# A convolution with an attention gate: side taps of 63 columns without padding, and another order of the prologue

## The chip, the core and the metric

The kernel runs on one core of one Trainium2 chip. The metric is the device time of one execution in microseconds (us); less is better. The core's engines work side by side and wait for each other through semaphores: the matrix engine (PE, with its weight loads shown apart as PEld), VectorE (DVE), ScalarE (ACT), GpSimd (POOL) and SyncE (SP), which issues most transfers. Here PE writes its sums to PSUM tiles of 512 float32 values a partition, which are called banks below; its operands lie in SBUF.

## What is computed

x is 8 images of 256 channels and 64 x 64 pixels. It is normalised over groups of 8 channels (`_gn`), and goes through a 3 x 3 convolution whose nine taps are gated by tanh:

```python
yc = relu(einsum('bnhw,mn->bmhw', x, w_c1) + b_c1)     # 256 -> 64 channels
c  = einsum('bmhw,nm->bnhw', yc, w_c2) + b_c2          # 64 -> 256: a gate for each channel
yd = relu(conv3x3(x, w_d1, b_d1))                      # 256 -> 64, 3 x 3
d  = einsum('bmhw,km->bkhw', yd, w_d2) + b_d2          # 64 -> 9: a gate for each tap
attn = 1.0 + tanh(d[:, None] + c[:, :, None])
out  = einsum('bnkhw,onk->bohw', patches(x) * attn, W) # nine taps, 256 -> 256
result = x_before_normalising + out
```

`patches` is x shifted by each tap, with zeros outside of the image.

## The kernel before

**Numbers.** A float32 factor is split in two float16 parts, a high and a low one, and a product is three matmuls: high x high, high x low, low x high. W and the small weights are first scaled by powers of two from their maxima: DVE takes the maximum of each partition (`weight_max`), puts it on a diagonal (`weight_diagonal`), PE multiplies by ones so that every partition gets all of them, and `weight_scale` makes the scales. W's own maximum is `weight_max(4)`: two reductions over 2560 and 2048 values a partition (line 694).

**Tiling.** The 256 channels are two halves h of 128 partitions. An image is four quarters q of 16 rows; a quarter has two halves b, the even and the odd rows: 8 rows of 64 columns, 512 columns, one PSUM bank. A quarter has 18 steps: b = 0, 1 and nine taps each, the centre tap first (`ORDER`). There are 8 x 4 x 18 = 576 steps.

**A step** g goes through all engines. PE makes the scores d + c of one tap (line 1021; in the first step of each half the channel gate anew, line 1017), ACT takes the tanh (line 562), DVE's `gate` makes u = (1 + t) times the shifted x (line 848), ACT's `high` rounds u to float16 `uh` (line 569), DVE's `low` subtracts it, `ul` (line 856), and PE's `outputs` adds W's tap times them to the bank `acc` (line 1068): 2 halves x 3 products x 2 turns, 12 pairs of matmuls of 64 rows by 128. A pair runs side by side in the two halves of the array; it is called a slot here. PE makes the scores four steps ahead of the outputs (`LEAD`). Scores g + 4 lie between the two turns of outputs g. After each half, DVE's `drain` adds `acc` to the image rows in `osb`, and SP stores them.

**The 3 x 3 convolution** for yd works a quarter ahead, on rows mixed into four windows (`row_window` makes their float32 values in `xt`, ACT's `rows_high` and `row_window_low` their parts `xth`, `xtl`): 36 slots of two matmuls of 128 by 64, 18 of them at the start of a quarter and 18 in step 5 (line 1087), in the order half h, tap column k, three products. POOL makes the windows and their low parts, in pieces that it lets go one a step when DVE's `low` is done.

**Padding.** The normalised x (`xn`) and the windows have rows of 66 columns, the outer two zero. A side tap reads 64 of 66 columns, from column 0 or 2. `u`, `uh` and `ul` have 64 columns for every tap. Rows are kept as [row, half, column], so a matmul for one half reads 8 runs of 64 values, 128 apart.

**The prologue**, some 55 us, does the first image's normalisation and the first quarter's convolution, from x itself (`x0h`, `x0l`) and not from windows (`conv_rows`, line 1109). Ahead of it PE runs 16 matmuls whose results nobody reads (`WARM`, line 1172). Behind it come the product of W's diagonal (line 1178), the channel products (line 1133, `channel_slots`), the tap products (line 1143) and the first scores. ACT makes the two hidden halves (lines 588 and 594, `hidden_d`, `hidden_c`) and `tap_bias` (line 600); DVE makes `yd_rest`, `yc_rest` and splits the taps' gates in three parts (`split_taps`, lines 829, 833, 836); SP swaps halves of yc (line 350). W is split tap by tap in the first nine steps, high parts by ACT (`weights_high`, line 555), low ones by DVE (`weights_low`, line 742). The order on each engine is written out by hand; each engine works off its list and waits where the list says so.

Of the kernel before, what the change touches and what calls it, by code (L numbers as in the profile page):

```python
# [38 lines left out]
P = 128  # L39
# [17 lines left out]
WARM = 16  # L57

FIRST_PIECES_AT = 1
# [26 lines left out]
def build(nc, x, w_d1, w_c1, w_out, w_c2, w_d2, vecs, delta, group_avg, eye_in, row_mix, out):  # L86
# [7 lines left out]
    SC = COLS + 2  # L94
    HR = R // 2 + 1
    ROW = H * SC
# [10 lines left out]
    with ExitStack() as ctx:  # L107
# [60 lines left out]
        gn3 = sb("gn3", [P, H])  # L168
        rstd = sb("rstd", [P, H])
# [28 lines left out]
        diag_w = spare2[:, 3 * nR:3 * nR + P]  # L198
# [19 lines left out]
        def rows_part(a):  # L218
            return a[:, 0].rearrange("p w r h c -> p (w r h c)")[:, 0:ROWS0].rearrange(
                "p (a r h c) -> p a r h c", a=2, h=H, c=SC)  # L220

# [47 lines left out]
        gnewton = sem("gnewton")  # L269
        xn_halves = sem("xn_halves")  # L270
# [46 lines left out]
        def flat(a):  # L317
            return a.rearrange("p r h c -> p (r h c)")

# [60 lines left out]
        def row_window(eng, q, c, part):  # L380
# [3 lines left out]
            return eng.tensor_tensor(xt[:, c % XT_SLOTS, part], flat(rows_of(q, first))[:, part],  # L384
                                     flat(rows_of(q, second))[:, part], op)

        def row_window_low(eng, q, c, part):
            w = WINDOWS[c]
            return eng.tensor_tensor(flat(xtl[:, q % 2, w])[:, part], xt[:, c % XT_SLOTS, part],  # L389
                                     flat(xth[:, q % 2, w])[:, part], ALU.subtract)  # L390
# [8 lines left out]
        def inside(q, b):  # L399

            return rows_of(q, 1 + b)[:, :, :, 1:1 + COLS].rearrange("p r h c -> p (r h) c")
# [6 lines left out]
        def _(pool):  # L408
            nc.gpsimd.memset(ghalf[:], -0.5)
            nc.gpsimd.memset(ones, 1.0)  # L410
            nc.gpsimd.memset(xn[:, 0, 0, :, 1:1 + COLS], 0.0)
            nc.gpsimd.memset(xn[:, 1, HR - 1, :, 1:1 + COLS], 0.0)
            for col in (0, SC - 1):
                ins = nc.gpsimd.memset(xn[:, :, :, :, col:col + 1], 0.0)
            ins.then_inc(zeroed, 1)
# [42 lines left out]
            def split_rows(p, q, g, x_low_of=None, root_of=None):  # L458
# [21 lines left out]
                def window(c):  # L480
                    for part in PARTS:
                        at_gate()
                        ins = row_window(nc.gpsimd, q, c, part)
                    ins.then_inc(xt_done, 1)

                def low_part(c):
                    pool.wait_ge(xt_done, WIN * p + c + 1)
                    pool.wait_ge(xth_done, WIN * p + c + 1)
                    for part in PARTS:
                        at_gate()  # L490
                        ins = row_window_low(nc.gpsimd, q, c, part)
# [17 lines left out]
            pool.wait_ge(xtl_done, WIN + 2)  # L509
            for c in (2, 3):  # L510
                row_window(nc.gpsimd, 1, c, WHOLE).then_inc(xt_done, 1)
            for c in (2, 3):
                pool.wait_ge(xt_done, WIN + c + 1)
                pool.wait_ge(xth_done, WIN + c + 1)
                for n, part in enumerate(PARTS):
                    pool.wait_ge(lo_done, FIRST_PIECES_AT + 2 * (c - 2) + n - 1 + LO0)
# [3 lines left out]
            def ahead(i, q):  # L520
# [3 lines left out]
                if q == 1 and i < B - 1:  # L524
                    split_rows(PAIRS * i + q + 2, (q + 2) % PAIRS, at, PAIRS * i + q + 1, i + 1)
                else:
                    split_rows(PAIRS * i + q + 2, (q + 2) % PAIRS, at)
# [13 lines left out]
        def _(act):  # L541
# [23 lines left out]
            def high(g, l):  # L565
# [3 lines left out]
                nc.scalar.activation(flat(uh[:, l % 4]), u[:, l % 2], ACT.Copy).then_inc(hi_done, 1)  # L569

            def rows_high(p, q, c):
                act.wait_ge(xt_done, WIN * p + c + 1)
                nc.scalar.activation(flat(xth[:, q % 2, WINDOWS[c]]), xt[:, c % XT_SLOTS],  # L573
# [31 lines left out]
            nc.scalar.activation(warm[:], vec[:, 0:1], ACT.Tanh)  # L605
            act.wait_ge(wscale_done, 1)
# [682 lines left out]
```

## Time and profile before

| | |
|---|---|
| median of 3 runs | 2090.14 us (2089.23 to 2090.53) |
| the profiled execution | 2088.77 us |
| its span, first to last instruction | 2087.0 us |
| PE busy | 2047.5 us, 98% of the span |
| DVE busy | 1796.8 us, 86% |
| ACT busy | 1594.3 us, 76% |
| POOL busy | 743.9 us, 36% |
| mean granted PE clock | 0.997 of full |

The page gives busy time by engine and the chain of work that ended last. Matmuls are pipelined, so a matmul's own duration in a row (0.38 us for 512 columns) is longer than the distance from its start to the next one's; what a stream of them takes is read from the starts. The windows view gives busy time in stretches that one chooses, with the granted clock (1.00 is 2.4 GHz, 0.50 is 1.2 GHz). The timeline gives start and duration of single instructions or runs of them.

### The profile page before, as it was taken

What the parts mean: (1) busy time and instruction counts of PE and PEld (TensorE: products, weight loads), DVE (VectorE), ACT (ScalarE), POOL (GpSimd) and SP (SyncE); (2) the same over time, 40 slices, a digit from 0 to 9 for tenths busy, and PEclk for the clock granted to TensorE, in tenths of its full rate; (3) what the DMA queues carried; (4) which work ended last, traced back from release to release, by engine and by line L of the source; (5) the groups of instructions that cost most, each with busy time, mean ns of one, the idle gap of its engine ahead of it and who ended that gap; (6) DMA issues with size and microseconds to landing.
All of it is one profiled execution on the core that took longest, in us unless ns stands there. A gap on an engine that the chain in (4) does not pass through costs nothing.

```text
span 2087.0 us, 44799 instructions
## 1 busy us (share of the span) xinstructions
PE 2047.5 (98%) x18246; PEld 869.1 (42%) x18246; DVE 1796.8 (86%) x1855; ACT 1594.3 (76%) x2158; POOL 743.9 (36%) x572
## 2 busy tenths in 40 slices
PE   4999999999999999999999999999999999999999
PEld 2344444444444444444444444444444444444444
DVE  7898889988889888898889988899888998888887
ACT  2878788777877787877787777877777777777776
POOL 3343333343343333433433333333334333334200
PEclk9899999999999999999999999999999999999999
DMA  4211003111031111211112011130111300111101
GB/s 161 102 47 46 27 27 127 41 47 46 7 127 42 47 47 37 96 47 42 46 47 107 26 42 47 47 127 7 47 42 46 127 26 28 42 46 47 46 7 61
DMA packets 33034, 115.81 MB, mean 55 GB/s; under 512 B 3008, under 2 KB 3648, under 8 KB 32576
## 3 DMA queue, kind: packets, MB, share of 16 engines
q1 hardware_dynamic: 32400, 112.83, 15.3%
q8 instruction: 145, 2.38, 0.5%
q14 instruction: 57, 0.47, 0.1%
q10 hardware_dynamic: 432, 0.14, 0.0%
HBM read 71.01 MB, written 33.55 MB: 50 GB/s over the span
## 4 chain that ended last, share of the span: by engine, by line
PE 88%; ACT 5%; DVE 4%; issue 2%; DMA 0%; ACTq 0%; DVEq 0%; SPq 0%
PE acc L1068 64%; PE yp L1087 12%; PE sc L1021 6%; PE sc L1017 2%; ACT t L562 2%; PE yp L1133 1%; PE yp L1068 1%; ACT uh L569 1%; DVE ul L856 1%; ACT xth L573 1%; DVE u L848 1%; PE yp L1143 1%; ACT wstage L588 1%; ACT yd L588 0%; DVE osb L868 0%
## 5 line engine op out<-in xcount | busy, mean ns | idle before, releaser
L562 ACT ACTIVATE t<-sc,vec 128x512 f32<-128x512 f32 x1152 | 715.5, 662 | 408.2 <-PE sc L1021 316.8
L848 DVE SCALAR_TENSOR_TENSOR u<-t,xn 128x1024 f32<-128x1024 f32 x576 | 704.1, 1222 | 250.9 <-ACT t L562 249.9
L1068 PE MATMUL acc<-uh,wh 64*128 64x512 f16 (+1 forms) x4504 | 863.3, 377 | 1.2 <-DVE osb L868 1.2
L1068 PE MATMUL acc<-uh,wl 64*128 64x512 f16 (+1 forms) x4504 | 855.6, 374 | 0.0
L1068 PE MATMUL acc<-ul,wh 64*128 64x512 f16 (+1 forms) x4504 | 855.6, 374 | 0.0
L856 DVE TENSOR_TENSOR ul<-u,uh 128x1024 f16<-128x1024 f32 x576 | 702.1, 1219 | 7.8 <-ACT uh L569 7.8
L569 ACT ACTIVATE uh<-u 128x1024 f16<-128x1024 f32 x576 | 611.8, 1062 | 0.4 <-DVE u L848 0.4
L384 POOL TENSOR_TENSOR xt<-xn 128x528 f32<-128x528 f32 (+1 forms) x242 | 341.9, 1413 | 569.1 <-DVE ul L856 525.5
L389 POOL TENSOR_TENSOR xtl<-xt,xth 128x528 f16<-128x528 f32 x244 | 316.9, 1299 | 506.5 <-DVE ul L856 495.9
L1068 PEld LDWEIGHTS acc<-uh,wh 64*128 64x128 f16 x4504 | 221.8, 94 | 398.8 <-PE acc L1068 153.4
L1068 PEld LDWEIGHTS acc<-uh,wl 64*128 64x128 f16 x4504 | 222.9, 94 | 260.3 <-issue 0.6
L1068 PEld LDWEIGHTS acc<-ul,wh 64*128 64x128 f16 x4504 | 222.8, 94 | 191.4 <-issue 0.4
L1021 PE MATMUL sc<-dpart,dsel 64*128 64x512 bf16 x1152 | 222.3, 378 | 6.0 <-ACT t L562 6.0
L1087 PE MATMUL yp<-xth,wdh 128*64 128x512 f16 x744 | 146.6, 391 | 0.0
L1087 PE MATMUL yp<-xtl,wdh 128*64 128x512 f16 x744 | 144.8, 386 | 0.0
L1087 PE MATMUL yp<-xth,wdl 128*64 128x512 f16 x744 | 144.7, 386 | 0.0
L573 ACT ACTIVATE xth<-xt 128x1056 f16<-128x1056 f32 x124 | 131.6, 1082 | 5.1 <-DVE xt L384 5.1
L868 DVE SCALAR_TENSOR_TENSOR osb<-acc,wdescale,osb 128x512 f32<-128x512 f32 x126 | 88.8, 746 | 13.6 <-PE acc L1068 8.2
L1021 PEld LDWEIGHTS sc<-dpart,dsel 64*128 64x128 bf16 x1152 | 58.7, 94 | 80.0 <-ACT t L562 18.0
L752 DVE BATCH_NORM_STATS2 bnst<-xraw 128x6 f32<-128x512 f32 x128 | 82.0, 682 | 0.0
L811 DVE TENSOR_TENSOR xcl<-xn,xch 128x1024 f16<-128x1024 f32 x48 | 80.3, 1714 | 0.0
L394 POOL TENSOR_TENSOR yc<-wstage,yc 128x512 f16<-128x512 f32 x31 | 37.7, 1216 | 116.0 <-DVE ul L856 70.0
(145 smaller groups left out, 1009.0 us busy)
## 6 DMA issues: line engine op xcount, KB each, us to landing
xraw<-in_x_dram SPq DMA_DIRECT2D x32, 1024.0 KB, 8.7
osb<-in_x_dram SPq DMA_DIRECT2D x32, 1024.0 KB, 5.0
out_dram<-osb SPq DMA_DIRECT2D x31, 1024.0 KB, 4.0
yc<-yc SPq DMA_DIRECT2D x64, 128.0 KB, 2.3
wstage<-in_w_out_dram SPq DMA_DIRECT2D x1, 1280.0 KB, 14.8
osb<-in_w_out_dram SPq DMA_DIRECT2D x1, 1024.0 KB, 16.5
out_dram<-osb SPq DMA_DIRECT2D x2, 512.0 KB, 2.8
uh<-in_w_d_dram SPq DMA_DIRECT2D x1, 576.0 KB, 4.0
```

The source lines that it names most:

```text
L384: return eng.tensor_tensor(xt[:, c % XT_SLOTS, part], flat(rows_of(q, first))[:, part], flat(rows_of(q, second))[:, part], op)
L389: return eng.tensor_tensor(flat(xtl[:, q % 2, w])[:, part], xt[:, c % XT_SLOTS, part], flat(xth[:, q % 2, w])[:, part], ALU.subtract)
L562: nc.scalar.activation(t[:, :, h, :], sc[:, h, :].rearrange("p (r c) -> p r c", c=COLS), ACT.Tanh, bias=vec[:, 2 + h:3 + h]).then_inc(t_do ...
L569: nc.scalar.activation(flat(uh[:, l % 4]), u[:, l % 2], ACT.Copy).then_inc(hi_done, 1)
L573: nc.scalar.activation(flat(xth[:, q % 2, WINDOWS[c]]), xt[:, c % XT_SLOTS], ACT.Copy).then_inc(xth_done, 1)
L752: ins = nc.vector.bn_stats(bnst[:, h, n, :], xraw[:, h, 512 * n:512 * n + 512])
L848: nc.vector.scalar_tensor_tensor(out=u[:, l % 2].rearrange("p (r c) -> p r c", c=COLS), in0=t[:].rearrange("p r h c -> p (r h) c"), scalar ...
L856: nc.vector.tensor_tensor(flat(ul[:, l % 4]), u[:, l % 2], flat(uh[:, l % 4]), ALU.subtract).then_inc(lo_done, 1)
L868: nc.vector.scalar_tensor_tensor(out=rows, in0=sum_of(2 * p + b)[:, m, :].rearrange("p (r c) -> p r c", c=COLS), scalar=wdescale[:, 4:5], ...
L1021: nc.tensor.matmul(sc[:, h, :], dsel[rows, b, k, :], dpart[rows, q % 2, :], start=False, stop=True, skip_group_check=True).then_inc(s_done, 1)
L1068: ins = nc.tensor.matmul(sum_of(n)[:, m, :].rearrange("p (r c) -> p r c", c=COLS)[:, rows], w[part, k, h, m * P:(m + 1) * P], v[part, l % ...
L1087: ins = nc.tensor.matmul(yp[M * half:M * half + M, 0 if pair[0] == 0 else 1, :], (wdh, wdh, wdl)[j][:, c, h, k, :], (xth, xtl, xth)[j][:, ...
```

## The change

Two things are done at once.

*Columns.* `xn`, the windows and `x0h` have rows of 64 columns, and nothing is padded at the sides. A side tap's patch has 63 columns (`cells`, `width`): `gate` writes only them to `u`, close together, and `uh` and `ul` hold each half's 8 x 63 = 504 values in one run (`patches`, `by_half`). A matmul reads this run and writes 8 runs of 63 columns into the bank, whose rows stay at 64. The convolution's side columns do the same with 63 of the 64 columns of a row, and it begins with k = 1, which covers the whole bank.

*Prologue.* ACT makes `x0h` straight from the raw image, scaled by `rstd` with the bias `gbias`, a new small DVE instruction, and also writes three of the four diagonals of the small weights. W's maximum and its diagonal come ahead of the two row windows that DVE makes, POOL's two windows come first (`FIRST_ORDER`), and POOL's low parts wait for the first gate. Two of nine splits of W (`W_FIRST`) come ahead of the first step. The normalisation of the third quarter goes from step 2 to step 0 in the first image. PE runs 16 more unread matmuls ahead of the first scores (`WARM_SCORES`).

```diff
-    SC = COLS + 2
-    ROW = H * SC
+    ROW = H * COLS
-        xn = sb("xn", [P, 2, HR, H, SC])
+        xn = sb("xn", [P, 2, HR, H, COLS])
-        xth = sb("xth", [P, 2, WIN, BR, H, SC], F16)
-        xtl = sb("xtl", [P, 2, WIN, BR, H, SC], F16)
+        xth = sb("xth", [P, 2, WIN, BR, H, COLS], F16)
+        xtl = sb("xtl", [P, 2, WIN, BR, H, COLS], F16)
...
+        def cells(l):
+            dx = ORDER[l % TAPS] % 3
+            return slice(1 if dx == 0 else 0, COLS - 1 if dx == 2 else COLS)
+        def width(l):
+            return cells(l).stop - cells(l).start
+        def patches(a, slot, l):
+            return a[:, slot].rearrange("p r h c -> p (r h c)")[:, 0:H * BR * width(l)]
+        def by_half(a):
+            return a.rearrange("p (h r c) -> p h r c", h=H, r=BR)
+        def gated(l):
+            return u[:, l % 2, 0:H * BR * width(l)].rearrange("p (r h c) -> p h r c", h=H, r=BR)
+        def patch_rows(a, part, l, h, rows):
+            w = width(l)
+            return patches(a, l % 4, l)[part, (h * BR + rows.start) * w:(h * BR + rows.stop) * w]
+        def conv_cells(kx):
+            first, last = (1 if kx == 0 else 0), (COLS - 1 if kx == 2 else COLS)
+            return slice(first, last), slice(first + kx - 1, last + kx - 1)
...
-                nc.scalar.activation(flat(uh[:, l % 4]), u[:, l % 2], ACT.Copy).then_inc(hi_done, 1)
+                nc.scalar.activation(by_half(patches(uh, l % 4, l)), gated(l), ACT.Copy).then_inc(hi_done, 1)
...
+            act.wait_ge(wmax_ready, 1)
+            for n in range(1, 4):
+                ins = nc.scalar.activation(diag[:, n * P:n * P + P], eye, ACT.Copy, scale=wmax[:, n:n + 1])
+            ins.then_inc(wmax_done, 1)
...
+            act.wait_ge(gbias_done, 1)
             for h in range(H):
-                act.wait_ge(xn_halves, h + 1)
-                nc.scalar.activation(x0h[:, :, :, h], xn[:, :, 0:BR + 1, h], ACT.Copy).then_inc(xth_done, WIN // H)
+                nc.scalar.activation(x0h[:, :, 1:BR + 1, h],
+                                     xraw[:, h, COLS:(PR + 1) * COLS].rearrange("p (r a c) -> p a r c", a=2, c=COLS),
+                                     ACT.Identity, bias=gbias[:, h:h + 1], scale=rstd[:, h:h + 1])
...
-                if p == 0 and e + 1 < TAPS:
-                    weights_high(e + 1)
+                if p == 0 and e + W_FIRST < TAPS:
+                    weights_high(e + W_FIRST)
...
             normalise(0, 1, 1)
-
-            dve.wait_ge(xn_done, 2)
+            weight_max(4)
+            weight_diagonal(diag_w, 4).then_inc(wmax_done, 1)
+
+            dve.wait_ge(xt_done, WIN + 2)
             for c in (0, 1):
                 row_window(nc.vector, 1, c, WHOLE).then_inc(xt_done, 1)
-            for c in (0, 1):
-                dve.wait_ge(xt_done, WIN + c + 1)
-                dve.wait_ge(xth_done, WIN + c + 1)
-                row_window_low(nc.vector, 1, c, WHOLE).then_inc(xtl_done, 1)
-            weight_max(4)
+            dve.wait_ge(xt_done, WIN + 3)
+            dve.wait_ge(xth_done, WIN + 3)
+            row_window_low(nc.vector, 1, 0, WHOLE).then_inc(xtl_done, 1)
             yd_rest(0)
-            weight_diagonal(diag_w, 4).then_inc(wmax_done, 1)
+            dve.wait_ge(wred_done, 2)
+            weight_scale(4, 1)
             dve.wait_ge(yc_high, 1)
             yc_rest(nc.vector, 0)
             for part in range(3):
                 split_taps(0, 0, part)
-            dve.wait_ge(wred_done, 2)
-            weight_scale(4, 1)
+            dve.wait_ge(xt_done, WIN + 4)
+            dve.wait_ge(xth_done, WIN + 4)
+            row_window_low(nc.vector, 1, 1, WHOLE).then_inc(xtl_done, 1)
             dve.wait_ge(wscale_done, 2)
+            for k in range(W_FIRST):
+                weights_low(k)
...
-                if q == 0 and e == NORMALISE_AT:
+                if q == 0 and e == (0 if i == 0 else NORMALISE_AT):
                     normalise(i, p + 2, 2)
...
                             ins = nc.tensor.matmul(
-                                sum_of(n)[:, m, :].rearrange("p (r c) -> p r c", c=COLS)[:, rows],
-                                w[part, k, h, m * P:(m + 1) * P], v[part, l % 4, rows, h, :],
+                                sum_of(n)[:, m, :].rearrange("p (r c) -> p r c", c=COLS)[:, rows, cells(l)],
+                                w[part, k, h, m * P:(m + 1) * P], patch_rows(v, part, l, h, rows),
                                 start=first, stop=False, skip_group_check=True)
...
             tap_products(0)
+            for n in range(WARM_SCORES):
+                nc.tensor.matmul(sc[:, 0, 0:warm_w.shape[1]], warm_w[:, 0:P], warm_w, start=True, stop=True)
```

On DVE in the prologue, before, from the second normalisation (`xn<-xraw`) on: `xt` are row windows, `xtl` their low parts, `wpart` the reductions of W, line 703 its diagonal, `yd` and `yc` the low parts of the hidden halves, lines 829 to 836 the split of the taps' gates.

```order
L798 TENSOR_SCALAR xn<-xraw,gmean,rstd 128x2x8x64 x2
L384 TENSOR_TENSOR xt<-xn 128x1056 x2
L389 TENSOR_TENSOR xtl<-xt,xth 128x1056 x2
L694 TENSOR_REDUCE wpart<-wstage 128x1
L694 TENSOR_REDUCE wpart<-osb 128x1
L697 TENSOR_TENSOR wmax<-wpart 128x1
L823 TENSOR_TENSOR yd<-u,yd 128x512
L703 TENSOR_SCALAR u<-uh,wmax 128x128
L394 TENSOR_TENSOR yc<-u,yc 128x512
L829 SCALAR_TENSOR_TENSOR dsb<-dhi,vec,dsb 128x512
```

The same place of DVE's list now (line 753 is W's diagonal; the tile `u` holds one of the two windows):

```order
L848 TENSOR_SCALAR xn<-xraw,gmean,rstd 128x2x8x64 x2
L744 TENSOR_REDUCE wpart<-wstage 128x1
L744 TENSOR_REDUCE wpart<-osb 128x1
L747 TENSOR_TENSOR wmax<-wpart 128x1
L753 TENSOR_SCALAR m<-uh,wmax 128x128
L424 TENSOR_TENSOR xt<-xn 128x1024
L424 TENSOR_TENSOR u<-xn 128x1024
L429 TENSOR_TENSOR xtl<-xt,xth 128x1024
L873 TENSOR_TENSOR yd<-u,yd 128x512
```

W's maximum and diagonal stand ahead of the windows, and one of the two low parts is no longer between the windows and `yd`; it follows the split of the taps' gates.

On PE in the steady part, before, in one output step of a side tap with its scores (line 1021) between the turns:

```order
L1068 MATMUL acc<-uh,wl 128x512 x2
L1021 MATMUL sc<-dpart,dsel 128x512 x2
L1068 MATMUL acc<-uh,wh 128x512 x2
L1068 MATMUL acc<-ul,wh 128x512 x2
L1068 MATMUL acc<-uh,wl 128x512 x2
```

The same on PE now:

```order
L1126 MATMUL acc<-uh,wl 128x8x63 x2
L1079 MATMUL sc<-dpart,dsel 128x512 x2
L1126 MATMUL acc<-uh,wh 128x8x63 x2
L1126 MATMUL acc<-ul,wh 128x8x63 x2
L1126 MATMUL acc<-uh,wl 128x8x63 x2
```

The list is the same, and the output of the side taps is 8 rows of 63 columns.

## Rows read from the trace of the kernel before

**Rows 1.** The page: span, busy time by engine, chain by engine.

```profile
span 2087.0 us, 44799 instructions
PE 2047.5 (98%) x18246; PEld 869.1 (42%) x18246; DVE 1796.8 (86%) x1855; ACT 1594.3 (76%) x2158; POOL 743.9 (36%) x572
...
PE 88%; ACT 5%; DVE 4%; issue 2%; DMA 0%; ACTq 0%; DVEq 0%; SPq 0%
```

**Rows 2.** Windows, one image, one quarter: length, busy PE, PEld, DVE, ACT, POOL.

```profile
179.12:433.33 254.21, 253.81 (x2282) 107.63 (x2280) 221.07 (x226) 198.30 (x269) 96.00 (x73) 1.00 0.16 55
...
369.36:433.33 63.97, 63.97 (x573) 26.80 (x571) 58.24 (x67) 48.92 (x67) 23.02 (x19) 1.00 0.11 38
```

**Rows 3.** PE's waits after 60 us: total us, times, longest.

```profile
PE sc L1021 <- ACT t L562: 4.6, 9, 2.1
```

**Rows 4.** Timeline of PE, first and last of 12 and 6 output slots: start, duration.

```profile
64.92 0.35 PE L1068 MATMUL acc<-uh,wh 64*128 64x448 f16 x2
...
65.86 0.35 PE L1068 MATMUL acc<-uh,wl 64*128 64x448 f16 x2
...
434.19 0.38 PE L1068 MATMUL acc<-uh,wh 64*128 64x512 f16 x2
...
436.57 0.38 PE L1068 MATMUL acc<-uh,wl 64*128 64x512 f16 x2
```

**Rows 5.** Timeline of PE, five of 18 slots of the row convolution.

```profile
444.73 0.38 PE L1087 MATMUL yp<-xtl,wdh 128*64 128x512 f16 x2
...
445.16 0.39 PE L1087 MATMUL yp<-xth,wdh 128*64 128x512 f16 x2
...
445.85 0.39 PE L1087 MATMUL yp<-xth,wdh 128*64 128x512 f16 x2
...
447.88 0.38 PE L1087 MATMUL yp<-xth,wdh 128*64 128x512 f16 x2
...
448.31 0.38 PE L1087 MATMUL yp<-xth,wdl 128*64 128x512 f16 x2
```

**Rows 6.** Timeline of DVE in the prologue: windows, W's maximum, split taps, first gate.

```profile
32.83 2.43 DVE L384 TENSOR_TENSOR xt<-xn 128x1056 f32<-128x1056 f32 x2
...
37.65 2.81 DVE L694 TENSOR_REDUCE wpart<-wstage 128x1 f32<-128x2560 f32 x1
...
40.38 2.28 DVE L694 TENSOR_REDUCE wpart<-osb 128x1 f32<-128x2048 f32 x1
...
43.49 0.28 DVE L703 TENSOR_SCALAR u<-uh,wmax 128x128 f32<-128x128 f32 x1
...
48.48 0.75 DVE L829 SCALAR_TENSOR_TENSOR dsb<-dhi,vec,dsb 128x512 f32<-128x512 bf16 x1 [0.47 <-ACT dhi L600]
...
49.73 1.55 DVE L836 SCALAR_TENSOR_TENSOR dpart<-dhi,vec,dsb 128x512 bf16<-128x512 bf16 x1
...
54.71 1.23 DVE L848 SCALAR_TENSOR_TENSOR u<-t,xn 128x1024 f32<-128x1024 f32 x1 [2.27 <-ACT t L562]
```

**Rows 7.** Timeline of PE in the prologue.

```profile
23.05 5.28 PE L1172 MATMUL sc<-wdh 128*128 128x384 f16 x16
...
39.58 1.04 PE L1109 MATMUL yp<-xtl,wdh 128*64 128x512 f16 x7
...
43.83 0.49 PE L1178 MATMUL acc<-u,uh 128*128 128x128 f32 x2 [3.20 <-DVE u L703]
...
45.73 0.82 PE L1143 MATMUL yp<-yd,wd 128*128 128x512 f16 x3
...
51.43 1.46 PE L1017 MATMUL sc<-yc,wc 64*128 64x512 f16 x6 [4.88 <-DVE dpart L836]
```

**Rows 8.** Timeline of ACT: the first tanh.

```profile
53.33 1.24 ACT L562 ACTIVATE t<-sc,vec 128x512 f32<-128x512 f32 x2 [2.94 <-PE sc L1021]
```

**Rows 9.** Windows around the first scores; the third number from the end is the clock.

```profile
45.00:50.00 5.00, 1.55 (x11) 0.39 (x7) 2.14 (x4) 4.16 (x6) 0.45 (x1) 0.90 0.13 30
50.00:55.00 5.00, 2.17 (x10) 0.63 (x10) 2.56 (x8) 2.06 (x4) 0.74 (x1) 0.50 0.11 23
```

More of the change, by code:

```diff
@@ L410, in _ @@
             nc.gpsimd.memset(ones, 1.0)
[L411 to L415, printed above, removed]
+            nc.gpsimd.memset(xn[:, 0, 0], 0.0)
+            nc.gpsimd.memset(x0h[:, 0, 0], 0.0)
+            nc.gpsimd.memset(xn[:, 1, HR - 1], 0.0).then_inc(zeroed, 1)
             pool.wait_ge(w_loaded[0], 16)
@@ L482, in window @@
                         at_gate()
[L483 removed]
+                        ins = row_window(nc.gpsimd, p, c, part)
                     ins.then_inc(xt_done, 1)
@@ L506, in _ @@
             root(0)
-            pool.wait_ge(xtl_done, WIN + 2)
-            for c in (2, 3):
+            pool.wait_ge(xn_done, 2)
+            for c in FIRST_ORDER[0:2]:
                 row_window(nc.gpsimd, 1, c, WHOLE).then_inc(xt_done, 1)
[L512 to L516, printed above, removed]
+            for n, c in enumerate(FIRST_ORDER[0:2]):
+                pool.wait_ge(xt_done, WIN + n + 1)
+                pool.wait_ge(xth_done, WIN + n + 1)
+                for m, part in enumerate(PARTS):
+                    if n == 0 and m == 0:
+                        pool.wait_ge(u_done, U0 + 1)
+                    else:
+                        pool.wait_ge(lo_done, 2 * n + m + LO0)
                     ins = row_window_low(nc.gpsimd, 1, c, part)
@@ L880, in _ @@
                 link(ins)
-            for n in range(4):
-                ins = weight_diagonal(diag[:, n * P:n * P + P], n)
-            ins.then_inc(wmax_done, 1)
+            dve.sem_inc(wmax_ready, 1)
+            weight_diagonal(diag[:, 0:P], 0).then_inc(wmax_done, 1)
             for c in range(CHUNKS // PAIRS):
@@ L1068, in outputs, with conv_sums @@
                             ins = nc.tensor.matmul(
-                                sum_of(n)[:, m, :].rearrange("p (r c) -> p r c", c=COLS)[:, rows],
-                                w[part, k, h, m * P:(m + 1) * P], v[part, l % 4, rows, h, :],
+                                sum_of(n)[:, m, :].rearrange("p (r c) -> p r c", c=COLS)[:, rows, cells(l)],
+                                w[part, k, h, m * P:(m + 1) * P], patch_rows(v, part, l, h, rows),
                                 start=first, stop=False, skip_group_check=True)
                 ins.then_inc(used if turn == 1 else turned, 1)
-            slots = [(pair, h, k, j) for pair in ((0, 3), (1, 2)) for h in range(H) for k in range(3)
+            slots = [(pair, h, k, j) for pair in ((0, 3), (1, 2)) for h in range(H) for k in (1, 0, 2)
                      for j in range(3)]
+            def conv_sums(half, bank):
+                return yp[M * half:M * half + M, bank, :].rearrange("p (r c) -> p r c", c=COLS)
             def conv_slots(p, q, first, count, root_of=None):
@@ L1085, in conv_slots @@
                         pe.wait_ge(geps_done, root_of + 1)
+                    sums, inside_of = conv_cells(k)
                     for half, c in enumerate(pair):
                         ins = nc.tensor.matmul(
-                            yp[M * half:M * half + M, 0 if pair[0] == 0 else 1, :], (wdh, wdh, wdl)[j][:, c, h, k, :],
-                            (xth, xtl, xth)[j][:, q % 2, c, :, h, k:k + COLS],
-                            start=(h == 0 and k == 0 and j == 0), stop=(h == H - 1 and k == 2 and j == 2))
+                            conv_sums(half, 0 if pair[0] == 0 else 1)[:, :, sums], (wdh, wdh, wdl)[j][:, c, h, k, :],
+                            (xth, xtl, xth)[j][:, q % 2, c, :, h, inside_of],
+                            start=(h == 0 and k == 1 and j == 0), stop=(h == H - 1 and k == 2 and j == 2),
+                            skip_group_check=True)
                     if s == len(slots) - 1:
@@ L1098, in conv_rows @@
                 for h in range(H):
-                    for j, k in [(j, k) for k in range(TAPS) for j in (0, 2)] + [(1, k) for k in range(TAPS)]:
-                        if j == 1 and k == 0:
+                    for j, k in [(j, k) for k in ORDER for j in (0, 2)] + [(1, k) for k in ORDER]:
+                        if j == 1 and k == ORDER[0]:
                             pe.wait_ge(xtl_done, WIN // H * (h + 1))
-                        elif j == 0 and k == 0:
+                        elif j == 0 and k == ORDER[0]:
                             pe.wait_ge(xth_done, WIN // H * (h + 1))
+                        sums, inside_of = conv_cells(k % 3)
                         for half in range(2):
@@ L1129, in channel_slots @@
                         if p == 0:
-                            rows = (x0h, x0l, x0h)[j][:, (1 + half) % 2, (1 + half) // 2:(1 + half) // 2 + BR, h, 1:1 + COLS]
+                            rows = (x0h, x0l, x0h)[j][:, (1 + half) % 2, (1 + half) // 2:(1 + half) // 2 + BR, h]
                         else:
```

96 lines of the change are left out of this document (56 added, 40 removed).

## The prediction

> **What bounds the kernel now.** I read the page first: busy time by engine and the chain that ended last. The matrix engine (PE) is busy 2047.5 of 2087.0 us and PE matmuls are 88% of the chain [rows 1]. Busy PE is not PE at its peak, so I read next how it is used. One image lasts 254.21 us with PE busy for 253.81 of them; in the fullest quarter of an image PE is busy for all 63.97 us, VectorE (DVE) for 58.24 and ScalarE (ACT) for 48.92 [rows 2]. After the first 60 us PE waits for ACT's tanh 4.6 us in all, 2.1 us of it at once [rows 3]. So from about 60 us on PE's own instructions make the time; a change there is worth what a matmul's start moves, and a change ahead of that is worth what the first steps start earlier.
>
> What a matmul takes is the distance between starts. Two run side by side in one "slot" (two 64-row halves, or two 64-column halves). In the outputs of line 1068, eleven slots of 512 columns go from 434.19 to 436.57, 0.216 us each; five of 448 columns go from 64.92 to 65.86, 0.188 each [rows 4]. So a slot is paid by the column: 0.216/512 = 0.42 ns a column, and 8 columns are 3.4 ns.
>
> The row convolution of line 1087 is not paid by the column alone. Its slots run over half h, then tap column k, then three products. The two starts after 444.73 and the two after 447.88 lie 0.215 apart; the twelve slots between 445.16 and 447.88 take 0.227 each, and the three of h=0, k=1 (445.16 to 445.85) 0.230 [rows 5]. All have 512 columns and write one unbroken bank; they differ in where their eight rows of 64 float16 values start. With rows of 66 values, h=0, k=0 and h=1, k=2 start at a multiple of 8 bytes; the others at 2, 4 or 6 bytes past one. So rows that start off 8 bytes cost 11 ns a slot, 14 at the worst: 1.4 to 1.7 ns a row.
>
> **The change part by part.**
>
> *Outputs of the side taps.* Six of the nine taps look one column left or right. They lose the column that is padding: eight rows of 63, 504 columns for 512, read as one unbroken run, written as eight runs of 63 into a bank with rows of 64. There are 576 steps, 384 of them side taps, with 12 slots each: 4608 slots. In 384 of them (first and last row of an image) a row is left out already, and 7 columns go, not 8. The sum is 4224 x 3.4 + 384 x 3.0 ns = 15.4 us, all on the path, as PE is the bound. This takes a broken write to cost nothing. No row shows one: every output so far is one run. The ends are a row of 63 that costs as one of 64 (gain 0), and a penalty for each row like that of [rows 5] (rival below). I take nothing, since reading eight separate rows at an aligned start already costs nothing (0.215 in rows 5 against 0.216 in rows 4), and keep both ends.
>
> *Row convolution.* Rows are now 64 values. k=1 starts aligned and full; k=0 has 63 from an aligned start; k=2 has 63 from 2 bytes past one, and ends on a boundary. I put all at the aligned 0.216. The twelve slow slots of 18 gain 0.011 each, 0.13 us; 31 windows have two runs of 18: 62 x 0.13 = 8.1 us. If 63 columns are paid by the column, 12 slots gain 3.4 ns more: 10.6 us. If the six k=2 slots pay for their start (0.230 x 63/64 = 0.226), 4.4 us are left.
>
> *DVE and ACT.* Their side patches shrink by 16 of 1024 values and are read half by half. In the fullest quarter DVE has 63.97 - 58.24 = 5.7 us free [rows 2] for 36 gate and low instructions, so each may become 0.16 us longer before DVE binds. Costed at nothing. GpSimd's windows shrink by 3%, off the path.
>
> *Prologue.* Before: the last matmul of the first convolution ends at 39.58 + 1.04 = 40.62, and PE stands still until 43.83 [rows 7]. It waits for the diagonal of W's maximum, which DVE writes at 43.49, because DVE makes two row windows and their low parts from 32.83 on and reads W only from 37.65 (2.81 + 2.28 us) [rows 6]. Now W's maximum comes ahead of the windows: it starts at about 32.8 and its diagonal is there at about 38.3, ahead of 40.62. The windows behind it, 2.4 us, and one low part of 1.2 end at about 42, when ACT's first hidden half (two ACT instructions from 40.7) is ready too, so DVE is late for nothing; the second low part goes behind the split of the taps, ahead of the first gate. The channel slots move 3.2 us forward, and with them the second hidden half, the tap bias and the split of the taps, which begins at 48.48 and whose last part ends at 51.28 [rows 6]; the first scores at 51.43 wait for it [rows 7]. So scores start at about 48.2. They run at half clock today: the granted clock was 0.90 of full over 45 to 50 us and 0.50 (1.2 GHz) over 50 to 55 [rows 9], after PE had stood still between its tap products at 45.73 and 51.43 [rows 7]. The 16 new warm matmuls fill 2.6 us of that gap, half of what the first 16 take at half clock (5.28 us [rows 7]). At full clock the scores' 1.9 us (51.43 to the tanh at 53.33 [rows 7, 8]) become 0.95. Together 3.2 + 0.9 = 4.1 us at the first gate, now at 54.71 [rows 6].
>
> Beside that: ACT writes three of the four diagonals, which puts the first scales some 0.15 us later; ACT halves x straight from the raw image 1 us earlier, which is worth nothing, as PE is in its first warm matmuls until 23.05 + 5.28 = 28.33 [rows 7]. The third quarter's normalisation moves from step 2 to step 0, and two of nine splits of W go ahead of the first gate, on engines that would wait there. I carry 4.1 us to the end. Low end 2.2: the 3.2 us less 1 us for scores that still run at half clock. High end 6.2: the 2.1 us wait of [rows 3], behind the normalisation in step 2, goes as well.
>
> **Sum:** 15.4 + 8.1 + 4.1 = 27.6 us. The profiled execution took 2088.77 us with a span of 2087.0, so 2061.2; against the median of 2090.14 it is 2062.5. I forecast 2062 us.
>
> **Rivals.**
> 1. *A row of 63 is written in the time of 64.* Reads in [rows 5] behave so that a row is paid in whole pieces; if writes do too, side outputs stay at 0.216 and their 15.4 us are not there. 2090.1 - 8.1 - 4.1 = 2077.9 us. For it: 63 is odd, and one row in two starts or ends inside a pair. Against it: nothing yet shows a write to matter.
> 2. *Broken writes slow PE: slower than before.* One mechanism: each of eight rows of an output pays on the write side what a misaligned row pays on the read side, 1.7 ns. A slot takes 0.2126 + 0.0134 = 0.226 in place of 0.216, 4224 x 9.9 + 384 x 8.5 ns = 45 us; the convolution's side slots pay as well and its gain falls to about 1. With the prologue: 2090 + 45 - 1 - 4 = 2130 us. It decides from 27.6 us / 36,500 rows = 0.76 ns a row. For it: rows cost on the read side. Against it: only off 8 bytes, and half of the side taps start theirs at a row's first column.
> The Trainium skill (PSUM — Partial Sum Buffer, "Specifications (TRN2)") speaks for this one: cachelines there are "8-byte (any non-contiguous AP slows matmuls significantly)", and the outputs of the side taps become non-contiguous. By that sentence the time would be above 2090; no run here shows such an output.
> 3. *The prologue gives nothing.* DVE's first steps carry W's low parts and the normalisation, and PE waits for tanh there [rows 3] whatever starts earlier. Then 2066 us, inside the forecast's own range.
>
> **How the numbers follow.** Forecast 0.62, rival 1 0.17, rival 2 0.14, rival 3 0.07. The forecast's range: 15.4 + 10.6 + 6.2 = 32.2 down to 2058; rival 1 with the poor ends of the convolution and the prologue (4.4 + 2.2) gives 2083. The range of 2058 to 2082 holds all but rival 2 and edges, 0.83. A measurement here can tell 0.2% (4.2 us) from no change. Faster by more than that: all but rival 2 and little of rival 1, 0.83; within it 0.04; slower 0.13.
>
> **What would show it.** Side output slots 0.2126 apart (0.216 for rival 1, 0.226 for rival 2); all convolution slots near 0.216; an image of 254.21 - 1.92 - 1.04 = 251.2 us; PE without the gap after the first convolution, the granted clock at 1.0 in the first scores, and the first gate near 50.6. Wrong: an image of over 253 us; PE waits for DVE in the fullest quarter; a first gate later than 52.5.

## The result, and the profile after

| | median, us | from – to | runs |
|---|---|---|---|
| before | 2089.52 | 2088.56 – 2090.53 | 7 |
| after | 2082.92 | 2082.19 – 2083.57 | 7 |

The ratio is 0.9967, with a 95% interval of 0.9957 to 0.9976: the changed kernel is 6.6 us faster. The forecast was 2062 with a range of 2058 to 2082, so only a quarter of the expected 27.6 us came, and the time lies 0.9 us above the range.

The page of the changed kernel answers to [rows 1]: PE is still busy for 98% of the span and holds 88% of the chain. The windows answer to [rows 2], with the same columns: an image and its fullest quarter.

```profile
span 2080.4 us, 44832 instructions
PE 2045.4 (98%) x18262; PEld 877.6 (42%) x18262; DVE 1780.5 (86%) x1853; ACT 1589.6 (76%) x2163; POOL 728.1 (35%) x571
...
PE 88%; ACT 6%; DVE 3%; issue 3%; DMA 0%; ACTq 0%; POOL 0%; SPq 0%; DVEq 0%
```

```profile
173.32:427.40 254.08, 253.86 (x2282) 108.66 (x2280) 219.29 (x226) 197.47 (x269) 93.98 (x73) 1.00 0.16 55
363.15:427.40 64.25, 64.25 (x575) 27.25 (x573) 58.09 (x68) 48.84 (x68) 22.80 (x19) 1.00 0.11 38
```

An image takes 254.08 us, where 251.2 was forecast and "over 253" named as the sign of an error. Nearly all of the gain lies ahead of the third quarter. Take a step to begin with its matmul on `dsel`: step 36 begins 5.8 us earlier than before (173.97 for 179.77), step 540 6.9 us (1952.19 for 1959.11).

The timeline of PE shows why (columns: start, duration). First the six slots of a left tap (cells 1 to 63, 504 columns), then the six of a right tap (cells 0 to 62); the first and the last of each. [rows 4] hold such slots of before.

```profile
763.42 0.38 PE L1126 MATMUL acc<-uh,wh 64*128 64x504 f16 x2
...
764.52 0.38 PE L1126 MATMUL acc<-uh,wl 64*128 64x504 f16 x2
...
753.64 0.38 PE L1126 MATMUL acc<-uh,wh 64*128 64x504 f16 x2
...
754.72 0.38 PE L1126 MATMUL acc<-uh,wl 64*128 64x504 f16 x2
```

Five distances make 1.10 us for the left tap, 0.220 each, and 1.08 for the right one, 0.216. The rows have two digits, so the slots are given below as means over every start in the trace (in each group of six, the four distances behind the first one: some 1,300 for each kind of tap).

| slot, us | left tap | right tap | full tap |
|---|---|---|---|
| before | 0.2158 | 0.2158 | 0.2158 |
| after | 0.2192 | 0.2167 | 0.2158 |
| forecast | 0.2126 | 0.2126 | 0.216 |

With 7 rows in place of 8 it is 0.1930 and 0.1900, for 0.1892 before. So the side taps, meant to get 15.4 us shorter, got longer: 2112 x 3.4 + 192 x 3.8 + 2304 x 0.9 ns = 10.0 us by the slots.

The row convolution did what was forecast. Nine of its 18 slots answer to [rows 5]:

```profile
756.81 0.38 PE L1150 MATMUL yp<-xtl,wdh 128*64 128x512 f16 x2
757.03 0.38 PE L1150 MATMUL yp<-xth,wdl 128*64 128x512 f16 x2
757.24 0.38 PE L1150 MATMUL yp<-xth,wdh 128*64 128x504 f16 x2
...
758.54 0.38 PE L1150 MATMUL yp<-xth,wdh 128*64 128x512 f16 x2
```

From 756.81 to 758.54 are eight distances of 0.216, full rows, rows of 63 from a row's start and rows of 63 from 2 bytes past it alike, to the two digits of the rows. The two steps of a quarter that hold a run of 18 went from 7.031 to 6.912 and from 7.049 to 6.947 us; without their side outputs, which got longer, that is 0.125 and 0.128 a run, 62 x 0.126 = 7.8 us.

In the prologue, DVE's timeline answers to [rows 6], PE's to [rows 7], ACT's to [rows 8]:

```profile
32.24 2.81 DVE L744 TENSOR_REDUCE wpart<-wstage 128x1 f32<-128x2560 f32 x1
...
37.47 0.29 DVE L753 TENSOR_SCALAR m<-uh,wmax 128x128 f32<-128x128 f32 x1
...
45.58 0.75 DVE L886 SCALAR_TENSOR_TENSOR dpart<-dhi,vec,dsb 128x512 bf16<-128x512 bf16 x1
...
49.34 1.22 DVE L900 SCALAR_TENSOR_TENSOR u<-t,xn 128x1024 f32<-128x1024 f32 x1 [0.54 <-ACT t L603]
```

```profile
23.07 4.28 PE L1238 MATMUL sc<-wdh 128*128 128x384 f16 x16
...
38.11 1.03 PE L1174 MATMUL yp<-xtl,wdh 128*64 128x504 f16 x7
39.07 0.49 PE L1244 MATMUL acc<-m,uh 128*128 128x128 f32 x2
...
42.83 2.76 PE L1251 MATMUL sc<-wdh 128*128 128x384 f16 x16
46.90 0.82 PE L1075 MATMUL sc<-yc,wc 64*128 64x512 f16 x6 [1.31 <-DMA yc<-yc]
```

```profile
47.96 1.24 ACT L603 ACTIVATE t<-sc,vec 128x512 f32<-128x512 f32 x2 [1.50 <-PE sc L1079]
```

The first gate is at 49.34 us, 5.4 earlier than before and 1.3 earlier than forecast. The gap behind the first convolution is gone, and the first scores take 0.82 us for 1.46. What they wait for has changed. Before, it was the split of the taps' gates (`dpart` in [rows 7]); now that ends at 45.58 + 0.75 = 46.33, and they wait for SP's transfer of yc. Three pieces of the chain that ended last (start, duration):

```profile
43.19 0.60 DVE yc L434
...
44.45 2.36 DMA yc<-yc
...
46.90 0.82 PE sc L1075 x6
```

### The profile page after: what moved, and what is told of

Its sections match the earlier page's. It is cut to its first block, busy times and chain, and to the rows that moved or that the text cites. A ratio compares the mean times of both kernels' runs of the same rounds, so it can differ in the third digit from the quotient of the medians.

```text
span 2080.4 us, 44832 instructions
## 1 busy us (share of the span) xinstructions
PE 2045.4 (98%) x18262; PEld 877.6 (42%) x18262; DVE 1780.5 (86%) x1853; ACT 1589.6 (76%) x2163; POOL 728.1 (35%) x571
## 4 chain that ended last, share of the span: by engine, by line
PE 88%; ACT 6%; DVE 3%; issue 3%; DMA 0%; ACTq 0%; POOL 0%; SPq 0%; DVEq 0%
PE acc L1126 65%; PE yp L1150 12%; PE sc L1079 6%; ACT t L603 2%; PE sc L1075 2%; PE yp L1126 1%; ACT uh L610 1%; PE yp L1199 1%; ACT xth L614 1%; PE yp L1209 1%; DVE u L900 1%; ACT yd L629 1%; ACT wstage L629 1%; PE acc L1098 0%; DVE bnst L802 0%
## 5 line engine op out<-in xcount | busy, mean ns | idle before, releaser
L900 DVE SCALAR_TENSOR_TENSOR u<-t,xn 128x1008 f32<-128x1008 f32 (+1 forms) x576 | 697.4, 1211 | 262.8 <-ACT t L603 261.3
L1126 PE MATMUL acc<-uh,wh 64*128 64x504 f16 (+3 forms) x4504 | 866.3, 379 | 0.6
L1126 PE MATMUL acc<-ul,wh 64*128 64x504 f16 (+3 forms) x4504 | 859.5, 376 | 0.0
L1126 PE MATMUL acc<-uh,wl 64*128 64x504 f16 (+3 forms) x4504 | 859.5, 376 | 0.0
L908 DVE TENSOR_TENSOR ul<-u,uh 128x1008 f16<-128x1008 f32 (+1 forms) x576 | 694.6, 1206 | 7.4 <-ACT uh L610 7.3
L610 ACT ACTIVATE uh<-u 128x1008 f16<-128x1008 f32 (+1 forms) x576 | 609.0, 1057 | 0.4 <-DVE u L900 0.4
L424 POOL TENSOR_TENSOR xt<-xn 128x512 f32<-128x512 f32 (+1 forms) x242 | 333.0, 1376 | 568.4 <-DVE ul L908 530.2
L429 POOL TENSOR_TENSOR xtl<-xt,xth 128x512 f16<-128x512 f32 x244 | 309.4, 1268 | 515.3 <-DVE ul L908 498.0
L614 ACT ACTIVATE xth<-xt 128x1024 f16<-128x1024 f32 x123 | 127.2, 1054 | 8.5 <-POOL xt L424 7.7
```

The lines of the kernel that those rows point to most:

```text
L424: return eng.tensor_tensor(window_of(p, c)[:, part], flat(rows_of(q, first))[:, part], flat(rows_of(q, second))[:, part], op)
L429: return eng.tensor_tensor(flat(xtl[:, p % 2, w])[:, part], window_of(p, c)[:, part], flat(xth[:, p % 2, w])[:, part], ALU.subtract)
L610: nc.scalar.activation(by_half(patches(uh, l % 4, l)), gated(l), ACT.Copy).then_inc(hi_done, 1)
L614: nc.scalar.activation(flat(xth[:, q % 2, WINDOWS[c]]), window_of(p, c), ACT.Copy).then_inc(xth_done, 1)
L900: nc.vector.scalar_tensor_tensor(out=u[:, l % 2, 0:H * BR * width(l)].rearrange("p (r c) -> p r c", r=BR * H), in0=t[:, :, :, c].rearrange ...
L908: nc.vector.tensor_tensor(by_half(patches(ul, l % 4, l)), gated(l), by_half(patches(uh, l % 4, l)), ALU.subtract).then_inc(lo_done, 1)
```

## The experiments

All times are medians; ratios are to the kernel before. The changed kernel is "after".

**1. Side patches back in rows of 64.** The columns that are padding stay out; only the close packing is undone.

```diff
 def patches(a, slot, l):
-    return a[:, slot].rearrange("p r h c -> p (r h c)")[:, 0:H * BR * width(l)]
+    return a[:, slot].rearrange("p r h c -> p (r h) c")[:, :, 0:width(l)]
...
 def patch_rows(a, part, l, h, rows):
-    w = width(l)
-    return patches(a, l % 4, l)[part, (h * BR + rows.start) * w:(h * BR + rows.stop) * w]
+    return a[part, l % 4, rows, h, 0:width(l)]
```

> The changed kernel, but the 63 columns of a side tap's row lie in rows of 64 of uh and ul, as in the kernel before, so that an output reads eight runs of 63 and writes eight runs of 63. In the changed kernel a slot of a left tap (cells 1 to 63) takes 0.2192 us, one of a right tap (cells 0 to 62) 0.2167, one of a full tap 0.2158; the convolution's slots of eight rows of 63, read from rows of 64, take 0.2161. Theory A (a broken write costs only because it meets a packed read): both side slots go to 0.216, 2304 x 3.1 + 2304 x 0.6 ns = 8.5 us less than the changed kernel, about 2074.5 us. Rival B (a broken write costs by itself): slots stay at 0.2167 and 0.2192, about 2083 us.

Measured: 2076.18 us, ratio 0.9932 (0.9919 to 0.9944). Left taps 0.2158, right taps 0.2167. Theory A holds for the left taps, which had the larger excess; the 0.9 ns of the right ones stayed. This version beats both kernels.

**2. One unbroken write.** Reads as in after.

```diff
-    sum_of(n)[:, m, :].rearrange("p (r c) -> p r c", c=COLS)[:, rows, cells(l)],
+    unbroken(sum_of(n)[:, m], rows, l),
...
+def unbroken(a, rows, l):
+    first = cells(l).start
+    return a[:, first:first + (rows.stop - rows.start) * width(l)]
```

> The changed kernel, but a side tap's output writes 504 cells in one run, from cell 1 for a left tap and from cell 0 for a right one (so the sums land in other cells than they belong to); the packed read stays. Theory: the read of one run of 504 is paid by the column, 504 x 0.4215 ns = 0.2126 us for both sides, 2082.9 - 2304 x 6.6 - 2304 x 4.1 ns = about 2058 us. Rival (the packed read itself costs, its half or its first row starting off a boundary): slots stay at 0.2167 and 0.2192. Rival (the odd first cell of the write costs): the left tap stays longer than the right one.

Measured: 2063.71 us. Right taps 0.2125, left taps (from cell 1) 0.2133, which is 506 columns of 0.4215 ns: 504 cells from cell 1 touch 253 pairs of cells. The packed read costs what its columns cost; the write's breaks were the loss. By the slots, 2304 x 5.9 + 2304 x 4.2 ns = 23.3 us are gone from after, by the time 19.2 (the sum at the end of the next section comes back to that).

**3. Both edits together.**

> Both edits: side taps are read as eight runs of 63 from rows of 64 and written as one run of 504 cells (the sums land in other cells than they belong to). If the rows of the read are paid in whole pieces of four values, the slots take 0.2158 as rows of 64 do, about 2074 us. If only a broken write has a price, 0.2126, about 2058 us.

Measured: 2075.04 us, both side slots 0.2158. So a row of 63 float16 values that is read by itself takes at least the time of 64, with either write: the saving needs both an unbroken read and a write that doesn't cost. The size of a piece shows in experiment 2: its slots with a row left out read 441 values in one run and take 0.1871 us, as 444 columns do (442 would be 0.1863), so the read is paid in pieces of four values.

**4 and 5. Other widths of the packed rows.** The edit of experiment 4; experiment 5 takes cells 1 to 62 and 0 to 60.

```diff
 def cells(l):
-    return slice(1 if dx == 0 else 0, COLS - 1 if dx == 2 else COLS)
+    return slice(4 if dx == 0 else 0, COLS - 2 if dx == 2 else COLS)
```

> The changed kernel with other widths of the packed rows: left taps take 60 columns (cells 4 to 63), right taps 62 (cells 0 to 61); the columns between are left out of the sums. By the column alone: 480 x 0.4215 = 0.2023 us left, 496 x 0.4215 = 0.2091 right. If each row's end has a price of its own, as for 63 columns (6.6 ns a slot left, 4.1 right): 0.209 left, 0.213 right. If rows are paid in whole pieces of four cells: 0.2023 left, 0.2158 right. If in pieces of two: 0.2023 left and 0.2091 right. By the third the time is about 2082.9 - 2304 x 16.9 - 2304 x 0.9 ns = 2042 us.

> The changed kernel with other widths of the packed rows: left taps take 62 columns that begin at an odd cell (1 to 62), right taps 61 (0 to 60); the columns between are left out of the sums. If the write is paid in whole aligned pairs of cells, 62 from an odd cell touch 32 pairs, as 64 columns: 0.2158 or a little over; 61 from cell 0 touch 31 pairs, as 62 columns: 0.2092 or a little over. If it is the odd width that costs and not the odd start: left 0.2092, right 0.2058 + 4 ns. If only the number of columns counts: 0.2092 and 0.2058.

```profile
746.89 0.36 PE L1126 MATMUL acc<-uh,wh 64*128 64x480 f16 x2
...
747.70 0.37 PE L1126 MATMUL acc<-ul,wh 64*128 64x480 f16 x2
```

Four distances make 0.81 us. Over all starts:

| cells of a row | columns of a slot | slot, us | by 0.4215 ns a column | by whole pairs |
|---|---|---|---|---|
| 4 to 63 | 480 | 0.2025 | 0.2023 | 0.2023 |
| 0 to 61 | 496 | 0.2092 | 0.2091 | 0.2091 |
| 0 to 60 | 488 | 0.2100 | 0.2057 | 0.2091 |
| 1 to 62 | 496 | 0.2158 | 0.2091 | 0.2158 |

The times were 2034.24 and 2062.38 us. (The 2042 of the expectation is for pieces of four cells, which the right taps' 0.2092 rules out; by the slots measured it would be 2027.) All four rows agree with a write that is paid in whole aligned pairs of cells (8 bytes of float32), within 0.9 ns. Eight broken rows of even width from an even cell cost nothing extra.

**6. The places of the two writes swapped.**

> The changed kernel with the places of the two side taps' writes swapped: a left tap's packed patch is written to cells 0 to 62 and a right tap's to cells 1 to 63 (the sums land one cell off). If the first cell of the write decides the slot: left 0.2167, right 0.2192 us. If it is the patch that is read: left stays at 0.2192 and right at 0.2167. The time is about 2083 us either way.

Measured: 2082.43 us; left taps 0.2167, right taps 0.2192. The first cell of the write decides, not the patch.

**7 and 8. Sums and patches by columns.** If eight rows of one column lie next to each other, a side tap drops 8 cells at one end, and its read and its write are one run each, from an even cell. Built on experiment 1; the sums that leave out a row keep their rows.

```diff
 def patch_rows(a, part, l, h, rows):
+    if columns_first(l):
+        n = BR * width(l)
+        return patches(a, l % 4, l)[part, h * n:h * n + n]
...
+def sum_cells(a, l, rows):
+    if columns_first(l):
+        return a[:, cells(l).start * BR:cells(l).stop * BR]
```

> The kernel with side patches in rows of 64 (2076.2 us), with one more edit: in six of an image's eight sums (all but its first and its last, which leave out a row) the accumulator and the patches lie by columns, eight rows of one column next to each other, so that a side tap reads and writes 504 values in one run, from value 8 or from value 0. ACT's halving and DVE's low part read u across its rows for that, and DVE reads the sum across when it drains it. Theory (only a run that is broken at odd places costs): 3456 of the side slots go to 0.2125 from 0.2158 (left) and 0.2167 (right), 1728 x 3.3 + 1728 x 4.2 ns = 13.0 us, about 2063 us. Rival (the read across rows makes halving and low part longer, and DVE or ACT become the bound): with DVE's 5.7 us of free time in the fullest quarter [rows 2], low parts more than 0.3 us longer turn it into a loss, over 2076 us.

> The kernel whose sums and patches lie by columns, with halving and low part going through u in its own order and writing uh and ul across (16 bytes from value to value) in place of reading u across. There the read across made ACT's halving 1831 ns and DVE's low part 1811 ns long, and the time 2325 us, though a side tap's slot fell to 0.2125. Theory (only float32 values read across are slow): halving 1.1 us, low part 1.2 us, the time about 2063 us. Rival (any order across is slow): both near 1.8 us, about 2325 us.

Measured: 2325.08 us (ratio 1.1123) and 3499.22 us (1.6737). PE did what was expected, side slots of 0.2124 in the six sums. The groups of DVE and ACT show the price, first reading u across (experiment 7), then writing across (8); columns: busy us, mean ns, idle time ahead.

```profile
L925 DVE TENSOR_TENSOR ul<-u,uh 128x1008 f16<-128x1008 f32 (+1 forms) x576 | 1042.9, 1811 | 79.8 <-ACT uh L627 72.6
...
L627 ACT ACTIVATE uh<-u 128x1008 f16<-128x1008 f32 (+1 forms) x576 | 1054.8, 1831 | 0.4 <-DVE u L917 0.4
```

```profile
L925 DVE TENSOR_TENSOR ul<-u,uh 128x1008 f16<-128x1008 f32 (+1 forms) x576 | 2255.6, 3916 | 99.0 <-ACT uh L627 94.7
...
L627 ACT ACTIVATE uh<-u 128x1008 f16<-128x1008 f32 (+1 forms) x576 | 2217.2, 3849 | 0.4 <-DVE u L917 0.4
```

In after the same two groups take 1206 and 1057 ns:

```profile
L908 DVE TENSOR_TENSOR ul<-u,uh 128x1008 f16<-128x1008 f32 (+1 forms) x576 | 694.6, 1206 | 7.4 <-ACT uh L610 7.3
L610 ACT ACTIVATE uh<-u 128x1008 f16<-128x1008 f32 (+1 forms) x576 | 609.0, 1057 | 0.4 <-DVE u L900 0.4
```

The rival held for the read across, and the theory that only reads are slow fell: writes across took three to four times the plain form. ACT's halving shows it by itself, as it reads u in order there; DVE's low part also reads `uh` across. Laying out x itself by columns, which would spare both, was not tried.

**9. No warm matmuls ahead of the first scores.** `WARM_SCORES` 0 for 16.

> The changed kernel without the 16 matmuls between the tap products and the first scores. Theory: PE stands still there and the first scores run at half clock, as before the change: first gate at about 50.3 in place of 49.34 us, 2083.9 us in all. Rival: the convolution before it has moved close enough that the first scores run at full clock anyway: no difference, 2082.9 us.

```profile
42.53 0.81 PE L1209 MATMUL yp<-yd,wd 128*128 128x512 f16 x3 [0.59 <-DVE yd L873]
47.27 1.46 PE L1075 MATMUL sc<-yc,wc 64*128 64x512 f16 x6 [3.93 <-DMA yc<-yc]
48.50 0.65 PE L1079 MATMUL sc<-dpart,dsel 64*128 64x512 bf16 x2
50.55 0.61 PE L1079 MATMUL sc<-dpart,dsel 64*128 64x512 bf16 x2 [1.39 <-ACT t L603]
```

The windows from 47 to 51 us, this kernel first, then after (third number from the end: granted clock):

```profile
47.00:51.00 4.00, 2.34 (x10) 0.63 (x10) 2.59 (x4) 1.83 (x3) 0.00 (x0) 0.50 0.00 0
```

```profile
47.00:51.00 4.00, 2.60 (x22) 0.95 (x19) 3.46 (x5) 2.22 (x4) 0.27 (x1) 1.00 0.00 0
```

Measured: 2083.67 us. At a granted clock of 0.50 (1.2 GHz) the first scores take 1.46 us again, and from their start to the second matmul on `dsel`, which waits for the first tanh, are 3.28 us for 2.44: the warm matmuls are worth 0.84 us, near the theory's 1.0. The medians differ by 0.75.

**10. ACT halves x from the normalised rows again.**

> The changed kernel, but ACT halves the first rows from the normalised xn, as before the change, and not straight from the raw image. The prediction put this at nothing. In the changed kernel the first convolution starts at 27.28 us, before at 28.26. If nothing is right, the first convolution starts near 27.3 and the time is 2082.9 us. Rival (the halved x came late for the convolution, and the 1.0 us that it started earlier came from this part): it starts near 28.3, the first gate is at 50.3, and the time is 2083.9 us.

```profile
23.57 4.66 PE L1235 MATMUL sc<-wdh 128*128 128x384 f16 x16
28.15 0.40 PE L1171 MATMUL yp<-xth,wh 128*64 128x512 f16 x1
```

Measured: 2083.41 us (0.9955 to 0.9979), which can't be told from after. The convolution starts at 28.15, as the rival had it, but not for its reason: PE comes straight from the warm matmuls, which began 0.5 us later. From the first warm matmul to the convolution are 4.58 us here, and 3.96 to 5.21 in the twelve profiles of kernels with the halving from raw x. ACT's first half is ready at 27.99 us here, 0.2 ahead of the convolution; behind a warm group as short as after's it would be about 0.2 late (an estimate: 27.99 - 0.50 = 27.49, against 27.28). So "nothing" stands for the time, and the 1.0 us by which after's convolution starts earlier than before's belongs to its shorter warm group, all but these 0.2 (4.28 us, and 5.28 in [rows 7]): its matmuls start 0.32 us apart and from the tenth on 0.16, where before's all start 0.32 apart.

**11. W's maximum behind the row windows again.**

```diff
-weight_max(4)
-weight_diagonal(diag_w, 4).then_inc(wmax_done, 1)
 dve.wait_ge(xt_done, WIN + 2)
 for c in (0, 1):
     row_window(nc.vector, 1, c, WHOLE).then_inc(xt_done, 1)
...
 row_window_low(nc.vector, 1, 0, WHOLE).then_inc(xtl_done, 1)
+weight_max(4)
+weight_diagonal(diag_w, 4).then_inc(wmax_done, 1)
```

> The changed kernel with W's maximum and its diagonal back behind DVE's two row windows and the first low part. In the changed kernel the row sum of W starts 0.31 us after the last start of the first convolution, before 3.58 after it. Theory (the place of W's maximum is worth the 3.27 us between these two): that gap is back, the first gate 3.3 us later, the time about 2086.2 us. Rival (ACT's halving of the hidden values is late next, since ACT now makes windows ahead of it): the gap is there again but under 1 us of it reaches the first gate, 2083 to 2084 us.

DVE's timeline, with what ended the wait ahead in brackets, and PE's row sum of W:

```profile
32.09 1.53 DVE L848 TENSOR_SCALAR xn<-xraw,gmean,rstd 128x1024 f32<-128x1024 f32 x2
38.40 1.23 DVE L424 TENSOR_TENSOR xt<-xn 128x1024 f32<-128x1024 f32 x1 [4.78 <-POOL xt L424]
...
41.96 2.81 DVE L744 TENSOR_REDUCE wpart<-wstage 128x1 f32<-128x2560 f32 x1
```

```profile
47.53 0.80 PE L1243 MATMUL acc<-m,uh 128*128 128x128 f32 x2 [7.34 <-DVE m L753]
```

Measured: 2091.18 us, ratio 1.0007 (0.9998 to 1.0016): 8.3 us more than after, and the whole gain gone. Both expectations fell. The change also gives the first two windows to GpSimd, and DVE now waits 4.78 us for them; in after, W's 5.1 us of maxima fill that time. The row sum starts 7.7 us after the convolution's last start. Behind that gap the clock is low (third number from the end), and PE's six channel slots start 0.43 us apart, for 0.22 in after:

```profile
47.50:51.00 3.50, 3.47 (x15) 1.44 (x16) 1.64 (x7) 0.00 (x0) 0.00 (x0) 0.52 0.00 0
```

From the first warm matmul to the first gate are 34.4 us, and 26.3 in after: 8.2 us, which is the loss.

**12. The third quarter's normalisation in step 2 again.**

> The changed kernel with the third quarter's first normalisation back in step 2. In the kernel before, PE waits 2.1 us for tanh around step 5 [rows 3]; in the changed kernel the start of step 14 lies 5.9 us earlier than before, where the first gate lies 5.4 earlier. If the move of the normalisation removes that wait: the time is 2.1 us longer here, 2085.0. If DVE has the same work before step 14 in either order: no difference, 2082.9 us.

Measured: 2082.88 us, no difference. PE's waits for tanh from 49 to 110 us show one of 2.2 us again, in a smaller sum than after's (columns: total, times, longest; first this kernel, then after):

```profile
PE sc L1079 <- ACT t L603: 4.7, 4, 2.2
```

```profile
PE sc L1079 <- ACT t L603: 6.5, 6, 1.6
```

DVE does the same work before step 14 in either order, and the wait only moves: from the first gate to the start of step 14 are 48.72 us here and 48.59 in after.

## Why the prediction was right or wrong

- **The bound: right.** PE's slots make the time. Each change of a slot in experiments 1 to 5 came out in the time, at 0.80 to 0.88 of what the slots' sum says against after. In 7 and 8 another engine was made the bound (DVE is busy for 92 and 94% of the span, PE for 90 and 70%).
- **Outputs of the side taps: the step that failed.** "This takes a broken write to cost nothing", and 15.4 us for it. A broken write costs nothing only in whole aligned pairs: a row of 63 cells always holds 32 of them, so nothing was to be gained. That is rival 1's place, though its 0.216 was still too good: left taps, which begin inside a pair and read a packed patch, take 0.2192. By the slots they cost 10.0 us, so the term missed by 25 (by the time some 8.4, the sum below). Evidence was at hand: [rows 5] showed whole pieces on the read side, and I took the aligned case there as a sign that breaks are free.
- **Rival 2 (a price for each broken row): not so.** The slots of 60 and 62 cells show none. Of the sentence that the prediction quotes from the Trainium skill (PSUM — Partial Sum Buffer, "Specifications (TRN2)"), the 8 bytes agree with the pairs of these runs; that any non-contiguous access pattern slows matmuls significantly doesn't (0.2025 us for eight rows of 60, and 480 columns at 0.4215 ns make 0.2023).
- **Row convolution: right, 7.8 us for 8.1.** All slots stand near 0.216. Its rows of 63 are paid as 64, so the high end (10.6) could not come, and the rows that begin 2 bytes past a boundary but end on one pay next to nothing: over all runs of 18 the distances at k = 2 are 0.2167, as for the right taps, whose cells 0 to 62 they share.
- **Prologue: the gap and the clock right, the path behind them not; 5.4 us for 4.1 at the first gate.** From the end of the first convolution to the row sum 3.27 us (forecast 3.2); the scores' clock 0.84 (0.9). But the forecast had the scores wait for the split of the taps, and they wait for SP's transfer of yc, which lands 0.5 us after the split's end. What I left out: the first convolution's own 54 slots lose 0.5 us with the misaligned rows, and in the profiled execution it began 1.0 us earlier, after a shorter warm group (experiment 10). That is luck, and part of the 5.4 us. In experiments 2, 3, 5 and 7, with the same prologue, the convolution begins 5.21 us after the first warm matmul, as before; the first gate comes 26.7 to 27.0 us after it, for 31.7 before. So 4.6 to 5.0 us are the change's. That the halving from raw x is worth nothing held in the time; the 2.1 us of the high end are not there (experiment 12). "DVE is late for nothing" held only because W's maxima fill the time until GpSimd's windows are there (experiment 11).
- **DVE and ACT at nothing: right.** The fullest quarter has DVE busy 58.09 us, before 58.24.

Sum, from one profiled span to the other: -5.8 us up to step 36, -1.1 from there to step 540 and +0.3 behind it make the -6.6 measured. In the middle stretch the convolution's 56 runs give -7.1 and PE's idle time some -1.3 (it falls from 0.40 to 0.22 us an image in the windows), so the side taps cost about 7.3 there, where the excess of their slots makes 8.7. Experiment 3 agrees: with all side slots at 0.2158 the same stretch is 7.4 us shorter than in after. Over all 576 steps that is some 8.4 us. Half of the difference to the slots lies in steps 12 and 13 of a quarter, which hardly got longer; why was not followed. Also open is why a write that begins inside a pair costs 3.4 ns a slot more when the read is packed and nothing when it comes row by row, and what the 0.9 ns are that rows pay which end inside a pair.

## What to carry to other kernels

Before you drop a column of a tile, ask in which pieces its rows are read and written: here float16 rows that are read one by one were paid in whole pieces of four, float32 sums in whole aligned pairs of cells, and an odd width saved nothing over the next even one. A saving of a few nanoseconds a slot is quick to test on the timeline by changing the width alone (60, 61, 62, 63). What an order of work is worth depends on what its neighbours now wait for: putting W's maximum back cost 8.3 us, not the 3.3 by which PE's gap had shrunk.

## What the runs showed that I had not expected

- Halving and low part with 16 bytes from one written float16 value to the next take 3849 and 3916 ns for 1057 and 1206; with u read across, 504 bytes from value to value, 1831 and 1811.
- From the start of the sixteen equal warm matmuls (at 23.0 to 24.4 us) to the first convolution are between 4.0 and 5.2 us in kernels that are the same up to there: the distance of their starts falls from 0.32 to 0.16 us behind the eighth at the earliest, or not at all. Of these 1.2 us up to 0.8 reach the first gate, which comes 26.3 to 27.0 us after the first warm matmul in the runs that leave the prologue as it is in after. Where the convolution follows within 4.5 us it is 26.3 in each, and more only from 5.0 us on: up to there something else sets the first gate.
